# Three rows of edge scores on TensorE, by turns and two fp32r products, and loads in other pieces over two queues

## The diff under test

Column 1 of sample 1 joins columns 2 and 3 on TensorE (`ON_PE`). The spread products become transposes, and the fp32 offset product becomes two fp32r products of the identity with high and low parts of c, which VectorE makes in a new stage. The first loads are cut into other pieces and sent over two queues; the sum of the first gate's weights gets its own load and stage. The warm-up has 7 products instead of 12. The lists of stages of TensorE, ScalarE and VectorE are put in another order in most places; only their first and last parts are shown.

```diff
-ON_PE = (2, 3)
+ON_PE = (1, 2, 3)
 # u5T moves from the pack `keep` to the pack `late`
 # SyncE
-            sp.dma_start(x_all[:, 0], x_nat[0]).then_inc(x_loaded[0], 16)
-            sp.dma_start(adjT[:, 0, 0:HT, :], adj_tr[0]).then_inc(adjT_loaded[0], 16)
-            sp.dma_start(adjT[:, 0, HT:NT, :], adj_tr[1]).then_inc(adjT_loaded[1], 16)
-            sp.dma_start(adjT[:, 1, 0:HT, :], adj_tr[2]).then_inc(adjT_loaded[2], 16)
-            sp.dma_start(adjT[:, 1, HT:NT, :], adj_tr[3]).then_inc(adjT_loaded[3], 16)
-            gates_end, end = TEMP["w3T"][1], TEMP["cheb"][1]
-            sp.dma_start(temp[:, 0:gates_end], temp_pack[:, 0:gates_end]).then_inc(gates_loaded, 16)
-            sp.dma_start(x_all[:, 1], x_nat[1]).then_inc(x_loaded[1], 16)
-            sp.dma_start(late[:, :], late_pack).then_inc(late_loaded, 16)
+            sp.dma_start(x_all[:, 0, 0:HT], x_nat[0, 0]).then_inc(x_first_loaded, 16)
+            quarter(0, 0)
+            quarter(1, 0)
+            weights("w4T", "w4T", w4_loaded)
+            weights("w5T", "w3T", gates_loaded)
             sp.dma_start(w_ext[:, 0:D], w_gat).then_inc(gat_loaded, 16)
-            sp.dma_start(temp[:, gates_end:end], temp_pack[:, gates_end:end]).then_inc(temp_loaded, 16)
             sp.dma_start(mask[:, :, :], adj_nat).then_inc(adjN_loaded, 16)
 # ScalarE
                 act.dma_start(keep[:, :], keep_pack).then_inc(keep_loaded, 16)
+                act.dma_start(x_all[:, 0, HT:NT], x_nat[0, 1]).then_inc(x_loaded[0], 16)
+                for a in range(2):
+                    act.dma_start(adjT[:, a, HT:NT, :], adj_tr[2 * a + 1]).then_inc(adjT_loaded[2 * a + 1], 16)
+                act.dma_start(x_all[:, 1].rearrange("p (a t) d -> p a t d", a=2),
+                              x_nat[1].rearrange("a p t d -> p a t d")).then_inc(x_loaded[1], 16)
+                act.dma_start(late[:, :], late_pack).then_inc(late_loaded, 16)
+                a, b = TEMP["cheb"]
+                act.dma_start(temp[:, a:b], temp_pack[:, a:b]).then_inc(temp_loaded, 16)
 # TensorE
             def edge_row(j):
...
                 for t in range(NT):
                     mm(edge_bank(j)[:, tile(t)], pq_cols[1][:, t, 0:1].to_broadcast([P, P]), ident, start=(t == 0),
-                       stop=False, skip_group_check=True)
+                       stop=False, is_transpose=True, skip_group_check=True)
             def edge_offset(j):
-                pe.wait_ge(pair_steps[1], 8)
-                mm(edge_bank(j)[:, :], ident, c_one[1][:, j:j + 1].to_broadcast([P, N]), start=False, stop=True,
+                if j == ON_PE[0]:
+                    pe.wait_ge(weight_steps, 9)
+                pe.wait_ge(pair_steps[1], 10)
+                mm(edge_bank(j)[:, :], ident_r[:, :], c_hi[:, j:j + 1].to_broadcast([P, N]), start=False, stop=False,
+                   skip_group_check=True)
+                mm(edge_bank(j)[:, :], ident_r[:, :], c_lo[:, j:j + 1].to_broadcast([P, N]), start=False, stop=True,
                    skip_group_check=True).then_inc(edge_rows_ready[1], 1)
-                    (warm_up, 12), (start_turn, 0, 0), (start_turn, 0, 1), (state_part, 0, 0, 0),
-                    (state_part, 0, 0, 1), (message_high, 0, 0, 0, 0), (message_high, 0, 0, 0, 1),
-                    (message_high, 0, 0, 1, 0), (message_high, 0, 0, 1, 1), (start_turn, 1, 0), (r_high, 0, 0, 0),
-                    (r_low, 0, 0, 0), (r_high, 0, 0, 1), (r_low, 0, 0, 1), (fold,), (candidate_part, 0, 0, 0),
+                    (warm_up, 7), (start_turn, 0, 0), (start_turn, 0, 1), (state_part, 0, 0, 0),
+                    (message_high, 0, 0, 0, 0), (message_high, 0, 0, 0, 1), (message_high, 0, 0, 1, 0),
+                    (message_high, 0, 0, 1, 1), (state_part, 0, 0, 1), (r_high, 0, 0, 0), (r_low, 0, 0, 0),
+                    (start_turn, 1, 0), (r_high, 0, 0, 1), (r_low, 0, 0, 1), (message_high, 1, 0, 1, 0), (fold,),
...
-                    (gather, 0, 0), (gather, 0, 1), (pair_means, 1), (edge_row, 3), (pair_sums, 1), (pair_row, 1),
-                    (gather, 0, 2), (gather, 0, 3), (edge_row, 2), (edge_offset, 2), (edge_offset, 3), (gather, 1, 0),
-                    (gather, 1, 1), (gather, 1, 2), (gather, 1, 3)):
+                    (lift, 1, 0, 1, 1), (gather, 0, 0), (gather, 0, 1), (pair_means, 1), (gather, 0, 2),
+                    (pair_sums, 1), (pair_row, 1), (gather, 0, 3), (edge_row, 1), (edge_offset, 1), (edge_row, 2),
+                    (edge_row, 3), (edge_offset, 2), (edge_offset, 3), (keep_warm, 6), (gather, 1, 0), (gather, 1, 1),
+                    (gather, 1, 2), (gather, 1, 3)):
 # ScalarE
-                    (edge_bend, 1, 0), (edge_bend, 1, 1), (edge_exp, 1, 0), (edge_exp, 1, 1), (edge_bend, 1, 2),
-                    (edge_exp, 1, 2), (edge_exp, 1, 3), (sigmoid, 1, 0), (sigmoid, 1, 1), (last_normalise, 0, 0),
-                    (sigmoid, 1, 2), (sigmoid, 1, 3), (last_normalise, 0, 1), (last_normalise, 0, 2),
+                    (edge_exp, 1, 0), (edge_bend, 1, 2), (edge_exp, 1, 1), (edge_exp, 1, 2), (edge_exp, 1, 3),
+                    (sigmoid, 1, 0), (sigmoid, 1, 1), (sigmoid, 1, 2), (sigmoid, 1, 3), (last_normalise, 0, 0),
+                    (last_normalise, 0, 1), (last_normalise, 0, 2), (last_normalise, 0, 3), (last_normalise, 1, 1),
 # VectorE
+            def w4_sum():
+                dve.wait_ge(w4_loaded, 16)
+                tt(w_sum[:, 0:D], w["w4T"][:, 0:D], w["w4T"][:, D:2 * D], ALU.add).then_inc(sums_ready, 1)
+            def column_parts():
+                dve.wait_ge(pair_steps[1], 8)
+                cp(c_hi[:, :], c_one[1][:, :]).then_inc(pair_steps[1], 1)
+                dve.wait_ge(pair_steps[1], 9)
+                rest(c_lo[:, :], c_one[1][:, :], c_hi[:, :]).then_inc(pair_steps[1], 1)
-                    (pair_offsets, 1), (pair_variance, 1), (column_terms, 1), (spread_inverse,), (direct_scores, 0),
-                    (direct_maximum, 0), (direct_scores, 1), (column_minimum, 1, 0), (direct_maximum, 1),
-                    (column_shift, 1, 0), (sigmoid_residual, 0, 0), (column_minimum, 1, 1), (sigmoid_residual, 0, 1),
-                    (column_shift, 1, 1), (edge_scores, 1, 2), (column_inverse, 1, 0), (edge_scores, 1, 3),
+                    (pair_variance, 1), (column_terms, 1), (column_parts,), (direct_scores, 0), (spread_inverse,),
+                    (direct_maximum, 0), (edge_scores, 1, 1), (column_minimum, 1, 0), (sigmoid_residual, 0, 0),
+                    (column_shift, 1, 0), (column_minimum, 1, 1), (edge_scores, 1, 2), (edge_scores, 1, 3),
```

More of the change, by code:

```diff
@@ L46, in build @@
 def build(nc, x_nat, adj_nat, adj_tr, keep_pack, late_pack, temp_pack, w_gat, out):
-    G, _, NT, D = x_nat.shape
+    G, _, _, HT, D = x_nat.shape
+    NT = 2 * HT
     N = NT * P
     H = N // 2
-    HT = NT // 2
     LAST = STEPS - 1
@@ L78, in build @@
         mask = wide("mask", [NT, N])
-        keep, temp = wide("keep", [KEEP["u5T"][1]]), wide("temp", [TEMP["cheb"][1]])
-        late = wide("late", [LATE["w_gatT"][1]])
+        keep, temp = wide("keep", [KEEP["u5_b"][1]]), wide("temp", [TEMP["cheb"][1]])
+        late = wide("late", [LATE["u5T"][1]])
         k = {n: keep[:, a:b] for n, (a, b) in KEEP.items()}
@@ L100, in build @@
         e_std = sb("e_std", [1])
+        c_hi, c_lo = sb("c_hi", [NT], F32R), sb("c_lo", [NT], F32R)
+        ident_r = wide("ident_r", [P], F32R)
         hT = each(wide, "hT", [N])
@@ L258, in _, with quarter, weights @@
         def _(sp):
-            sp.dma_start(x_all[:, 0], x_nat[0]).then_inc(x_loaded[0], 16)
-            sp.dma_start(adjT[:, 0, 0:HT, :], adj_tr[0]).then_inc(adjT_loaded[0], 16)
-            sp.dma_start(adjT[:, 0, HT:NT, :], adj_tr[1]).then_inc(adjT_loaded[1], 16)
-            sp.dma_start(adjT[:, 1, 0:HT, :], adj_tr[2]).then_inc(adjT_loaded[2], 16)
-            sp.dma_start(adjT[:, 1, HT:NT, :], adj_tr[3]).then_inc(adjT_loaded[3], 16)
-            gates_end, end = TEMP["w3T"][1], TEMP["cheb"][1]
-            sp.dma_start(temp[:, 0:gates_end], temp_pack[:, 0:gates_end]).then_inc(gates_loaded, 16)
-            sp.dma_start(x_all[:, 1], x_nat[1]).then_inc(x_loaded[1], 16)
-            sp.dma_start(late[:, :], late_pack).then_inc(late_loaded, 16)
+            def quarter(a, part):
+                sp.dma_start(adjT[:, a, part * HT:(part + 1) * HT, :], adj_tr[2 * a + part]).then_inc(
+                    adjT_loaded[2 * a + part], 16)
+            def weights(first, last, loaded):
+                a, b = TEMP[first][0], TEMP[last][1]
+                sp.dma_start(temp[:, a:b], temp_pack[:, a:b]).then_inc(loaded, 16)
+            sp.dma_start(x_all[:, 0, 0:HT], x_nat[0, 0]).then_inc(x_first_loaded, 16)
[3 more added lines that the diff above has]
+            weights("w5T", "w3T", gates_loaded)
             sp.dma_start(w_ext[:, 0:D], w_gat).then_inc(gat_loaded, 16)
-            sp.dma_start(temp[:, gates_end:end], temp_pack[:, gates_end:end]).then_inc(temp_loaded, 16)
```

(135 more changed lines are left out.)

263 lines of the change are left out of this document (77 added, 186 removed).

## The program it belongs to

```python
x = layernorm(x + ggnn(x, adj))        # 5 gated steps: z, r, tanh candidate
x = layernorm(x + gat(x, adj))         # masked softmax over rows, elu
x = layernorm(x + chebyshev(x, adj))   # powers 0..3 of adj times weights
x = layernorm(x + edge(x, adj))

def edge(x, gamma):                    # gamma = beta = adj
    e = (x @ a_i)[:, :, None] + (x @ a_j)[:, None, :]
    mean = e.mean((1, 2)); var = ((e - mean)**2).mean((1, 2))
    e = (e - mean) * rsqrt(var + 1e-14) * gamma + gamma
    e = where(e >= 0, e, 0.2 * e)
    alpha = softmax(e, axis=1)         # over i
    return sigmoid(einsum("bij,bjd->bid", alpha, x))
```

## Where the time went without the edit

| | before |
|---|---|
| time, median of 3 | 151.06 us (150.97 to 151.06) |
| profiled execution, its own time | 151.41 us |
| profiled execution, span of its slowest core | 149.6 us |
| TensorE matmul busy | 138.0 us (92%) |
| VectorE busy | 113.5 us (76%) |
| ScalarE busy | 96.0 us (64%) |
| GpSimd busy | 13.3 us (9%) |
| chain that ended last | PE 74%, DVE 10%, DMA 7%, issue 3% |

### One profiled run, no edit

One profiled execution on the slowest core, in us unless ns is written; L12 is line 12 of the kernel. 1 busy time (PEld: TensorE's weight loads), 2 busy tenths in 40 slices (PEclk: granted clock), 3 DMA queues, 4 the chain that ended last, 5 costly groups with the idle time before them and its releaser, 6 DMA issues.

```text
span 149.6 us, 3179 instructions; the slowest of 8 cores (147.8 to 149.6 us)
## 1 busy us (share of the span) xinstructions
PE 138.0 (92%) x1094; PEld 131.4 (88%) x1094; DVE 113.5 (76%) x421; ACT 96.0 (64%) x251; POOL 13.3 (9%) x40
## 2 busy tenths in 40 slices
PE   7997999999999999999999997999999999998820
PEld 7876999999999999999899874999999999994810
DVE  0339999999997799999998998914803398459961
ACT  3166877487887399782999955995133588119671
POOL 2000000000000000003000033000303100310150
PEclk9999999999999999999999999999999999999996
DMA  4999100000000000000000000000000000000012
GB/s 120 246 260 346 46 7 2 0 4 0 0 0 4 0 0 0 7 0 0 0 4 0 0 2 2 4 0 0 4 0 0 0 4 0 0 0 2 4 36 104
DMA packets 2319, 4.53 MB, mean 30 GB/s; under 512 B 256, under 2 KB 1152, under 8 KB 2176
## 3 DMA queue, kind: packets, MB, share of 16 engines
q1 hardware_dynamic: 2160, 4.13, 9.1%
q10 hardware_dynamic: 144, 0.20, 0.5%
HBM read 3.81 MB, written 0.52 MB: 29 GB/s over the span
## 4 chain that ended last, share of the span: by engine, by line
PE 74%; DVE 10%; DMA 7%; issue 3%; POOL 2%; SPq 2%; POOLq 1%; ACT 1%; DVEq 0%
PE bank L293 14%; PE bank L504 13%; PE bank L289 8%; PE bank L290 8%; DMA x_all<-x_nat 7%; PE bank L343 6%; PE bank L345 6%; PE bank L493 5%; PE bank L469 3%; PE bank L429 3%; PE bank L553 2%; DVE stats L1046 2%; PE bank L463 2%; POOL rstd L1332 1%; DVE moments L1057 1%
## 5 line engine op out<-in xcount | busy, mean ns | idle before, releaser
L504 PE MATMUL bank<-lifted,adjT 128*128 128x130 f32 x192 | 23.0, 275 | 0.0
L1332 POOL TENSOR_TENSOR rstd<-moments,minus_half 128x2 f32<-128x2 f32 x16 | 11.3, 707 | 128.0 <-DVE moments L1057 128.0
L504 PEld LDWEIGHTS bank<-lifted,adjT 128*128 128x128 f32 x192 | 22.2, 191 | 0.0
L343 PE MATMUL bank<-adjT_hi,hN_hi 128*128 128x256 f32 x72 | 19.0, 290 | 0.0
L345 PE MATMUL bank<-adjT_lo,hN_hi 128*128 128x256 f32 x72 | 18.5, 283 | 0.0
L289 PE MATMUL bank<-mT_hi,w_hi 128*128 128x256 f32 x60 | 17.9, 300 | 0.0
L290 PE MATMUL bank<-mT_hi,w_lo 128*128 128x256 f32 x60 | 16.9, 283 | 0.0
L293 PE MATMUL bank<-mT_lo,w_hi 128*128 128x256 f32 x60 | 16.5, 284 | 0.0
L345 PEld LDWEIGHTS bank<-adjT_lo,hN_hi 128*128 128x128 f32 x72 | 13.8, 191 | 0.0
L343 PEld LDWEIGHTS bank<-adjT_hi,hN_hi 128*128 128x128 f32 x72 | 13.7, 191 | 0.0
L293 PE MATMUL bank<-adjT_hi,hN_lo 128*128 128x256 f32 x72 | 13.0, 284 | 0.0
(11 more groups left out here) (171 smaller groups left out, 357.9 us busy)
## 6 DMA issues: line engine op xcount, KB each, us to landing
adjT<-adj_tr SPq DMA_DIRECT2D x4, 256.0 KB, 7.8
mask<-adj_nat SPq DMA_DIRECT2D x1, 1024.0 KB, 10.6
x_all<-x_nat SPq DMA_DIRECT2D x2, 256.0 KB, 7.4
out<-x_all SPq DMA_DIRECT2D x4, 128.0 KB, 2.1
...
```

Source lines behind the costliest of these rows:

```text
L343: mm(messages_in(g, a), hN_hi[g][:, j, :], adjT_hi[:, a, j, :], start=(j == 0), stop=False, skip_group_check=True)
L504: last = mm(cheb_rows(g, power, b)[:, t, :], adjT[:, b, j, tile(t)], lifted[g][:, nth, j, :], start=False, stop=(j == NT - 1), skip_group_ ...
L1332: tt(rstd[i][g][:, tiles], moments[i][g][:, tiles, 1], minus_half[:, tiles], ALU.pow).then_inc(rstd_ready[g], 1)
```

## Forecast, written ahead of the run

It took TensorE's wait for sample 1 to bound the start, a nearly always busy TensorE the middle, and VectorE and ScalarE the end. Terms of -0.7, -0.2 and -0.1 us sum to -1.0 us: 150.1 us, range 148.6 to 151.5 us.

## Measured

New time over old: 1.0322, so slower.

The changed kernel takes 155.9 us (median of 4, 155.22 to 156.68) against 151.06 us before: a ratio of 1.0322, 95% interval 1.0273 to 1.0371. It is slower by about 4.9 us. The profiled execution took 155.9 us; its cores span 151.1 to 154.1 us, against 147.8 to 149.6 us before.

What follows compares the result with a forecast made beforehand.

Steps and rivals of the forecast that it cites:

- the head: First messages and first gate: earlier summed weights and r products filling TensorE's idle time before sample 1 win 0.7 us.
- the middle: Stretch where TensorE is nearly always busy: reordered stages win part of 0.93 us idle or add waits; 0.2 us won.
- the tail: Edge scores at the end: VectorE saves work, but little of that gain reaches the end; 0.1 us won.
- The step that failed: At the start: r products, placed ahead of the wait for sample 1, fill TensorE's 0.94 us of idle time.
- The rival named: First steps and end: TensorE waits, ScalarE's last chain starts 0.35 us late; 151.7 us; chance of slower 0.23.
- The step inside it: At the end: parts of c and later column 1 scores start ScalarE's last chain about 0.35 us later.

## Looking back

### Why the prediction was wrong

The prediction was 150.1 us, faster, from three terms: 0.7 us won at the head, 0.2 us in the middle, 0.1 us at the tail. The kernel takes 155.9 us. The main cause is the loads. With the changed kernel's loads alone put into the kernel before, it took 156.29 us, 3.75% more than the 150.78 us beside it; with the loads of the changed kernel put back on one queue in the old order, it took 150.56 us, 0.16% less.

**The step that failed** is the first one. It said that the products of the r gate, put ahead of the turn that waits for sample 1, fill the idle time up to the landing of sample 1, and it let sample 1 and the late weights land when they did before, without a reason. It looked only at the bytes ahead of the first messages, which "hardly shrink", and not at what would now run beside the loads that come after them. The mask of 1,024 KB had stood behind everything on the one queue; now it ran beside sample 1 and the late weights. On the slowest core TensorE waited 2.06 us for sample 1 instead of 0.94 us, and another 1.10 us for the late weights, which landed at 16.6 us instead of 13.6 us and for which it had not waited before. Holding the mask back until the late weights had landed, and nothing else, brought the time from a ratio of 1.032 to 1.005, about 4.1 us of the 4.9 us. The other 0.8 us is the rest of the split: with the second queue gone too the ratio fell by a further 0.7%, to 0.998. A wait that fits this is the one for the second half of sample 0, which had moved to ScalarE's queue: with the mask held back seven of eight cores still wait for it, 0.33 to 2.80 us, and on one queue none does.

The Trainium skill, "DMA: Bandwidth & Descriptors", section "Issuing engines are not separate DMA queues", states that transfers started by several engines run on the same 16 DMA engines and interleave, and only the time to issue them is saved. This case's trace agrees: 362 GB/s on one queue in 12 to 14 us and 300 GB/s on two, and the last load landed at 17.5 us on one queue and at 17.7 us on two, so there was no added bandwidth, only another sharing of it.

**What the prediction did not count at all** is the clock. After the two waits the granted clock of the slowest core is 0.50 from 16 to 20 us, and 16 products start there in place of 36. With idle products put into the two waits, the loads as late as before, the clock held and the time was 154.04 us, a ratio of 1.021; so at least 1.7 us of the loss is the clock. The two cores that kept their clock in the changed kernel span 151.1 and 151.8 us, against 147.8 to 149.6 us before and 152.7 to 154.1 us on the six that lost it; by the medians, an estimate, the clock cost 2.0 us and all else, the waits above all, 2.8 us. The two granted values, 0.50 and 1.00, are TensorE's two levels of 1.2 and 2.4 GHz.

**The rival named** for a slower kernel was the shorter warm-up and the new order leaving TensorE waiting in the first steps, at 151.7 us. Of that, 0.35 us was the tail, and the other 0.3 us rested on no row. TensorE did wait there, but for neither reason: 12 products of warm-up in place of 7 left 156.23 us, and with one queue the 7 products and the new order cost nothing. The waits also came out larger than any term that was summed.

**What held, and what it was worth.** On the slowest core the first gate's weights, in a load and a sum of their own, were summed at 10.34 us instead of 12.72 us, and the r product stood ahead of the wait for sample 1. But the 0.7 us for this was too large even without the second queue. The 0.94 us of idle time that it was taken from was the longest of eight cores: in the kernel before three cores did not wait for sample 1 at all. And with one queue, and the r products in their new place, five cores still waited 0.47 to 1.35 us for sample 1. In time, the kernel on one queue took 150.56 us, and the kernel before with nothing but the new edge scores 150.62 us, both beside 150.78 us. So all that the change does ahead of the edge scores, without the second queue, is worth 0.06 us by the medians and 0.15%, about 0.2 us, by the ratios (0.9984 and 0.9999), where the head and the middle were put at 0.9 us. The middle term had the wrong sign in the trace: in the 67.74 us up to the attention layer's first output TensorE is idle for 0.64 us, and in the same work of the kernel before for 0.37 us.

**The tail** was put at 0.1 us won. The change to the edge scores alone left the time where it was, a ratio of 0.9999 (0.9989 to 1.0008). The step inside it was wrong in sign: the last exponential does not start 0.35 us later after the terms of c, but 0.39 us earlier (6.14 us after them instead of 6.53 us). The parts of c cost 0.31 us, close to the 0.35 us estimated; column 1 saves more than that on VectorE, where one instruction of 0.68 us now makes its scores and its maximum in place of two of 0.74 and 0.68 us. So the small gain came by another way than was argued. The stretch from the columns that the edge scores start from to the last normalisation is 0.23 us shorter on all eight cores' traces, and how much of that reaches the time is open.
